# A transformer layer on 128 tiles: waits left out on all engines, and the loop over the tiles written out

**Profile.** How to read it: one execution, slowest core, us unless ns; L and a number is a source line. 1 busy time by engine, 2 the same in 40 slices (tenths; PEclk the granted TensorE clock), 3 DMA queues, 4 the chain that set the end, 5 groups by cost and what they waited for, 6 DMA issues and landing times.

```text
span 3472.6 us, 108599 instructions
## 1 busy us (share of the span) xinstructions
PE 3300.9 (95%) x40908; PEld 2788.4 (80%) x40908; DVE 2462.0 (71%) x5452; ACT 2229.4 (64%) x4737; POOL 1432.4 (41%) x2180
## 2 busy tenths in 40 slices
PE   3799999999999999999999999999999999999997
PEld 2588888888788888888788887888878888888886
DVE  3577777777677767777677776777767777777773
ACT  0366666676666666676666676676666676666764
POOL 0344444444444444444444443444444444444431
PEclk7799999999999999999999999999999999999998
DMA  3000000000000000000000000000000000000000
GB/s 86 20 16 20 26 20 26 20 20 26 21 20 26 20 21 26 20 20 26 21 20 26 20 20 27 20 20 26 20 21 26 20 20 26 20 26 20 20 13 10
DMA packets 83233, 80.60 MB, mean 23 GB/s; under 512 B 11904, under 2 KB 82432, under 8 KB 82688
## 3 DMA queue, kind: packets, MB, share of 16 engines
q1 hardware_dynamic: 82688, 73.30, 7.0%
HBM read 56.49 MB, written 16.78 MB: 21 GB/s over the span
## 4 chain that ended last, share of the span: by engine, by line
PE 41%; issue 32%; POOL 12%; ACT 7%; DVE 7%; SPq 0%; DMA 0%; POOLq 0%; DVEq 0%; ACTq 0%
PE A L372 7%; PE sc L402 5%; POOL kcf L1212 4%; PE B L377 3%; PE A L470 3%; POOL qkf L1212 3%; POOL o_out L1296 3%; PE B L372 3%; DVE qkz L783 3%; PE B L378 3%; PE B L379 3%; PE A L589 2%; ACT pt_c L1064 2%; ACT L1064 2%; PE A L377 2%
## 5 line engine op out<-in xcount | busy, mean ns | idle before, releaser
L1212 POOL TENSOR_TENSOR kcf<-tkc,rope_c 128x256 f32<-128x256 f32 x128 | 124.3, 971 | 699.6 <-DVE tkc L769 699.6
L783 DVE TENSOR_REDUCE qkz<-sc 128x8 f32<-128x1024 f32 x256 | 301.7, 1220 | 50.5 <-PE sc L392 50.5
L1064 ACT ACTIVATE pt_s<-sc 128x512 f32<-128x512 f32 x512 | 264.3, 604 | 114.0 <-PE sc L392 114.0
L783 DVE TENSOR_REDUCE qcz<-sc 128x8 f32<-128x1024 f32 x256 | 300.3, 1215 | 0.0
L1220 POOL TENSOR_TENSOR rstd<-bmv,eps_t 128x1 f32<-128x1 f32 x384 | 84.2, 219 | 453.0 <-DVE bmv L749 453.0
L1064 ACT ACTIVATE pt_c<-sc 128x512 f32<-128x512 f32 x512 | 264.5, 604 | 7.0 <-PE sc L402 5.6
L1212 POOL TENSOR_TENSOR qkf<-tqk,rope_c 128x512 f32<-128x512 f32 x128 | 211.0, 1648 | 130.8 <-DVE tqk L765 130.8
L372 PE MATMUL A<-ident,qkz 128*128 128x128 f32 x1536 | 240.6, 280 | 15.3 <-DVE qkz L832 8.3
L1222 POOL TENSOR_TENSOR rstd<-rstd,mhalf 128x1 f32<-128x1 f32 x384 | 234.3, 610 | 30.1
L1212 POOL TENSOR_TENSOR qcf<-tqc,rope_c 128x256 f32<-128x256 f32 x128 | 93.5, 730 | 356.9 <-DVE tqc L765 356.9
L1021 ACT COPY kt_c<-A 128x512 f32<-128x512 f32 x128 | 74.9, 585 | 236.5 <-PE A L372 236.5
(11 more groups left out here) (231 smaller groups left out, 11676.0 us busy)
## 6 DMA issues: line engine op xcount, KB each, us to landing
rows_in<-in_x SPq DMA_DIRECT2D x128, 128.0 KB, 2.1
xt_f<-in_x_t SPq DMA_DIRECT2D x128, 128.0 KB, 2.1
rows_in<-in_ctx_t SPq DMA_DIRECT2D x128, 128.0 KB, 2.3
out<-o_out SPq DMA_DIRECT2D x128, 128.0 KB, 1.7
pt_s<-in_L_xattn_fc_w SPq DMA_DIRECT2D x1, 1024.0 KB, 4.8
rows_in<-in_L_xattn_fc_w SPq DMA_DIRECT2D x1, 1024.0 KB, 5.5
w_out_s<-in_L_xattn_sa_wo SPq DMA_DIRECT2D x4, 64.0 KB, 5.5
w_out_c<-in_L_xattn_ca_wo SPq DMA_DIRECT2D x4, 64.0 KB, 4.4
```

The lines of the kernel that those rows point to most:

```text
L783: dve.tensor_reduce(out, sc[:, 2 * h:2 * h + 2, :].rearrange("p r (g k) -> p r g k", g=G), AX_X, ALU.max, negate=True).then_inc(signal, 1)
L1064: act.activation(pt[c][:, r, :, :].rearrange("p g q -> p (g q)"), sc[:, r, :], ACT.Exp).then_inc(signal, 1)
L1212: pool.tensor_tensor(out[:, :].rearrange("p (h e) -> p h e", e=HD), t[:, :].rearrange("p (h e) -> p h e", e=HD), rope_c[:, :].unsqueeze(1) ...
```

**Timings so far.**

- median of 3 runs: 3473.52 us (3473.28 to 3475.9)
- the profiled execution, its time / its span: 3474.42 / 3472.6 us
- TensorE (PE): matmuls busy, share of the span: 3300.9 us, 95%
- VectorE (DVE) / ScalarE (ACT) / GpSimd (POOL) busy: 71% / 64% / 41%
- mean granted TensorE clock: 0.979 of full speed
- chain that ended last: PE 41%, issue 32%, POOL 12%, ACT 7%, DVE 7%
- instructions in the profile: 108599
- instruction fetch (two queues): 5.67 and 1.63 MB

**Reference program.**

```python
h = _ln(x, ln1_g, ln1_b)                       # 16 heads of 16 features
q, k, v = h @ sa_wq + sa_bq, h @ sa_wk + sa_bk, h @ sa_wv + sa_bv
x = x + (attn(rope(q * scale), rope(k), v, causal=True) @ sa_wo + sa_bo)
h = _ln(x, ln2_g, ln2_b)
q, k, v = h @ ca_wq + ca_bq, y @ ca_wk + ca_bk, y @ ca_wv + ca_bv
x = x + (attn(rope(q * scale), rope(k), v, causal=False) @ ca_wo + ca_bo)
h = _ln(x, ln3_g, ln3_b)
x = x + (gelu(h @ fc1_w + fc1_b) @ fc2_w + fc2_b)
# then: softmax attention of x over y, tanh of [x, attended] @ trans_W + trans_b, added to x
```

**Change tried.** On every engine, waits are left out where another wait of the program already makes the event certain. Some waits move from helpers into the steps, a few now wait for another event (`y_s` takes over `norm_s` from `project`), and the copy into `dtick` with the wait ahead of it goes. The loop is replaced by 136 slots written out, with constant counts. The order of the steps in a slot stays. Cut to its core:

```diff
-            for i in range(FIRST):
-                for u in range(U):
-                    slot(i, u)
-            with eng.Fori(FIRST, TILES // U - 1) as i:
-                for u in range(U):
-                    slot(i, u)
-            for u in range(U + LAGS):
-                slot(TILES // U - 1 + u // U, u % U)
+            for t in range(TILES + LAGS):
+                slot(t // U, t % U)
...
             def vs(at):
                 if live(at):
-                    pe.wait_ge(s["xt_lo"], n(at))
-                    after(at, (("x3t", 1, -5),), ...)
                     split3_k(B0[:, 0:E], (xt_hi, xt_lo), "sv").then_inc(s["vs"], 1)
...
             def p2s(at):
                 if live(at):
                     pe.wait_ge(s["qtm_s"], n(at))
-                    pe.wait_ge(s["kt_s"], n(at))
-                    after(at, (("exp_c", 4, -1),), (("max_s", 2, 1),))
                     heads(kt["s"][at[1] % NB["kt_s"]], qtm["s"], 2 * HD, False)
...
             def trkc(at):
                 if live(at):
                     pe.wait_ge(s["addkc"], n(at))
-                    after(at, (("x2", 1, 0),), (("qt_s", 1, 3),))
...
             def stats(k, src, at):
                 dve.bn_stats(bst[k - 1][:, :], src).then_inc(s[f"st{k}"], 1)
                 dve.wait_ge(s[f"st{k}"], n(at))
-                need(dve, s["nmr3" if k == 3 else f"var{k}"], n(at, 0))
-                dve.tensor_copy(dtick[:, :], eps_t[:, :])
                 dve.bn_aggr(bmv[k - 1][:, :], bst[k - 1][:, :]).then_inc(s[f"mv{k}"], 1)
...
             def tkc_(at):
                 if live(at):
-                    need(dve, s["coskc"], n(at, 0))
-                    need(dve, s["rotkc"], n(at, 0))
-                    plus_bias(tkc[:, :], B0[:, 0:E], bias_ckv[:, 0:E], s["kvc"], at, s["tkc"])
+                    dve.wait_ge(s["kvc"], n(at))
+                    plus_bias(tkc[:, :], B0[:, 0:E], bias_ckv[:, 0:E], s["tkc"])
...
             def addkc(at):
                 if live(at):
                     dve.wait_ge(s["rotkc"], n(at))
                     dve.wait_ge(s["coskc"], n(at))
-                    need(dve, s["trkc"], n(at, 0))
...
             def coskc(at):
                 if live(at):
                     pool.wait_ge(s["tkc"], n(at))
-                    need(pool, s["addkc"], n(at, 0))
                     cosines(kcf, tkc, E, s["coskc"])
```

More of the change, by code:

```diff
@@ L75, in build @@
         eps_t = sb("eps_t", [P, 1])
-        dtick = sb("dtick", [P, 1])
         wshapes = {"sqk": (KC, 2 * E), "sv": (KC, E), "ckv": (KC, 2 * E), "cq": (KC, E),
@@ L413, in vs @@
                 if live(at):
-                    pe.wait_ge(s["xt_lo"], n(at))
-                    after(at, (("x3t", 1, -5),), (("qt_c", 1, -1),), (("tkc", 1, -1), ("v_c", 1, -1),), (("ot_c", 1, -2),), (("cw", 1, -2),), (("ghia", 1, -4),), (("tqc", 1, -1),), (("v_s", 1, 0),))
                     split3_k(B0[:, 0:E], (xt_hi, xt_lo), "sv").then_inc(s["vs"], 1)
@@ L425, in trk_s @@
                 if live(at):
-                    pe.wait_ge(s["addqk"], n(at))
                     after(at, (("kt_c", 1, -1),), (("x2", 1, -2),), (("qt_s", 1, 1),))
@@ L431, in p1s @@
                 if live(at):
-                    pe.wait_ge(s["qt_s"], n(at))
                     pe.wait_ge(s["kr_s"], n(at))
@@ L439, in trqm_s @@
                 if live(at):
-                    pe.wait_ge(s["max_s"], 2 * n(at))
                     after(at, (("tqk", 1, 2),), (("ghib", 1, -3),))
@@ L453, in pv @@
                 va = vaug[c][at[1] % NB["vaug_" + c]]
-                pe.wait_ge(s["v_" + c], n(at))
                 for r in range(G):
@@ L467, in project @@
             def project(c, at, bank):
-                pe.wait_ge(s["norm_" + c], n(at))
                 for k in range(KC):
@@ L474, in y_s @@
                 if live(at):
-                    after(at, (("ot_s", 1, 1),))
+                    pe.wait_ge(s["norm_s"], n(at))
                     project("s", at, A0)
@@ L491, in trq_c @@
                 if live(at):
-                    pe.wait_ge(s["addqc"], n(at))
                     after(at, (("tkc", 1, 1), ("v_c", 1, 1),))
@@ L499, in p1c @@
                     pe.wait_ge(s["kr_c"], n(at))
-                    after(at, (("exp_s", 4, 2),), (("exp_c", 4, 0),))
                     heads(qt["c"], kr["c"], HD, True).then_inc(s["p1c"], 1)
@@ L511, in p2c @@
                     pe.wait_ge(s["qtm_c"], n(at))
-                    pe.wait_ge(s["kt_c"], n(at))
                     after(at, (("max_s", 2, 3),), (("max_c", 2, 1),))
@@ L523, in y_c @@
                     after(at, (("qt_s", 1, 4),), (("ftan", 1, -3),))
+                    pe.wait_ge(s["norm_c"], n(at))
                     project("c", at, A1)
@@ L532, in f1 @@
             def f1(at, bank, p, signal):
-                last = (at[0], at[1] - 1 + at[1] % M)
-                ph = (last[1] // M) % 2
-                pe.wait_ge(s["h3_lo"], n(last))
+                ph = ((at[1] - 1 + at[1] % M) // M) % 2
                 for cc in range(2):
@@ L595, in trfa @@
                     pe.wait_ge(s["fatt"], n(at))
-                    after(at, (("qtm_c", 1, 5),), (("fexp", 1, 1),))
                     pe.transpose(A1[:, 0:P], fexp[:, :], ident[:, :]).then_inc(s["trfa"], 1)
@@ L600, in fy0 @@
                 if live(at):
-                    pe.wait_ge(s["x3t"], n(at))
                     after(at, (("fatt_t", 1, 1),))
@@ L621, in vcw @@
                 if live(at):
-                    pe.wait_ge(s["ct_lo"], n(at))
                     after(at, (("ghia", 1, -1),), (("tqc", 1, 2),))
@@ L760, in per_head, with scaled_plus_bias, plus_bias @@
                 return ap.rearrange("p (h e) -> p h e", e=HD)
-            def scaled_plus_bias(out, bank, k, bias, ready, at, signal):
-                dve.wait_ge(ready, n(at))
-                dve.wait_ge(s[f"rstd{k}"], n(at))
+            def scaled_plus_bias(out, bank, k, bias, signal):
                 dve.scalar_tensor_tensor(out, bank, rstd[k - 1][:, 0:1], bias, ALU.mult, ALU.add).then_inc(signal, 1)
-            def plus_bias(out, bank, bias, ready, at, signal):
-                dve.wait_ge(ready, n(at))
+            def plus_bias(out, bank, bias, signal):
                 dve.tensor_tensor(out, bank, bias, ALU.add).then_inc(signal, 1)
@@ L777, in rotate, with maxima @@
                                   .broadcast_to([P, nh, 2, HD // 2]), ALU.mult).then_inc(signal, 1)
-            def maxima(c, at, signal):
-                dve.wait_ge(s["p1" + c], n(at))
+            def maxima(c, signal):
                 for h in range(2):
@@ L784, in maxima, with block_t @@
                                       AX_X, ALU.max, negate=True).then_inc(signal, 1)
-            def block_t(c, at, bank):
-                dve.wait_ge(s["pv_" + c], n(at))
+            def block_t(c, bank):
                 dve.transpose(ot[c][:, :, :].rearrange("p h j -> p (h j)"), bank[:, :]).then_inc(s["ot_" + c], 1)
@@ L815, in tqk_ @@
                 if live(at):
-                    need(dve, s["cosqk"], n(at, 0))
-                    need(dve, s["rotqk"], n(at, 0))
-                    scaled_plus_bias(tqk[:, :], A0[:, :], 1, bias_sqk[:, :], s["qk"], at, s["tqk"])
+                    dve.wait_ge(s["qk"], n(at))
+                    dve.wait_ge(s["rstd1"], n(at))
+                    scaled_plus_bias(tqk[:, :], A0[:, :], 1, bias_sqk[:, :], s["tqk"])
             def rotqk(at):
@@ L822, in rotqk @@
                     dve.wait_ge(s["tqk"], n(at))
-                    need(dve, s["addqk"], n(at, 0))
                     rotate(rs_qk[:, :], tqk[:, :], 2 * E, s["rotqk"])
@@ L836, in max_s @@
                 if live(at):
-                    maxima("s", at, s["max_s"])
+                    dve.wait_ge(s["p1s"], n(at))
+                    maxima("s", s["max_s"])
             def ot_s(at):
                 if live(at):
-                    block_t("s", at, A0)
+                    dve.wait_ge(s["pv_s"], n(at))
+                    block_t("s", A0)
             def norm_s(at):
@@ L848, in x1_ @@
                 if live(at):
[L849 to L852, removed]
+                    dve.wait_ge(s["y_s"], n(at))
+                    plus_bias(x1[:, :], A0[:, 0:E], xres_s[at[1] % NB["xres_s"]][:, :], s["x1"])
             def ln2(at):
@@ L861, in x2t_lo_ @@
                     dve.wait_ge(s["x2t_hi"], n(at))
-                    need(dve, s["qc"], n(at, 0))
                     minus_hi(x2t_lo[:, :, :], per_k(A0), x2t_hi[:, :, :], s["x2t_lo"])
@@ L866, in tqc_ @@
                 if live(at):
-                    need(dve, s["cosqc"], n(at, 0))
-                    need(dve, s["rotqc"], n(at, 0))
-                    scaled_plus_bias(tqc[:, :], B0[:, 0:E], 2, bias_cq[:, :], s["qc"], at, s["tqc"])
+                    dve.wait_ge(s["qc"], n(at))
+                    dve.wait_ge(s["rstd2"], n(at))
+                    scaled_plus_bias(tqc[:, :], B0[:, 0:E], 2, bias_cq[:, :], s["tqc"])
             def rotqc(at):
@@ L873, in rotqc @@
```

(68 more changed lines are left out.)

21 lines of the change are left out of this document (removed).

**Effect.** Run time went down by 1.7%.

| | before | after |
|---|---|---|
| median | 3473.46 us (3473.28 to 3475.90, 4 runs) | 3413.86 us (3412.69 to 3414.40, 4 runs) |
| ratio after / before | | 0.9826, 95% interval 0.9809 to 0.9843 |
| span of the profiled execution | 3472.6 us | 3411.6 us |

A forecast was written before the change was run, and what follows sets the result against it. The prediction took TensorE, busy 95% of the span, to bound the kernel. From 3473.5 us it took off 33 us for the loop's turns and 15 us for the waits, giving 3425 us, range 3392 to 3442.

The forecast's parts named there:

- The turns cost 6.60 us each: At the loop's turn, results come 32.22 us apart instead of 25.62; five turns, 33 us, all gone in straight code.
- Counts from registers: Within the loop body, counts taken from registers cost nothing; writing them as constants should not shorten a tile.
- The waits left out: Waits on events already past; only their issue time can be saved, most of it hidden behind queued matmuls.
- The waits bring 15 us: Leaving waits out saves an estimated 0.12 us a tile, 15 us over 128 tiles; nothing to 0.4 us possible.
- the two rows from which the 0.12 was estimated: Profile rows: 0.17 us issue at second self-attention score weight loads; 0.3 us cross-attention key transposes wait for VectorE.
- the 0.17 us of issue: Per tile, ahead of the second self-attention score product's weight loads, which lose two of three waits; shows savable issue time.
- The 0.3 us that the key's transposes wait for VectorE: Cross-attention key transposes' wait, 41.6 us in all, may shrink a little as VectorE and GpSimd steps lose waits.
- The way to the other side: Straight code's fetch stalls every 16 tiles and at two old borders, 6.6 us each: 3487 us; slower had chance 0.02.
- The small copies on VectorE: The small VectorE copies that the change removes are off the path; no saving was counted for them.

**Why the prediction was right, and where its reasons were wrong.**

The main cause of the measured 59.6 us is two separate things: the loop's five turns, 31.2 us (the kernel with the loop alone written out took 3442.16 us against 3473.35 for the kernel before), and two VectorE steps whose wait for a matmul came last behind waits for old events, about 26 us (with only those two steps changed on top of the written-out loop, by leaving five waits out or by turning their order, it took 3417.90 and 3417.00 us against 3474.69 on the same chip, that is 56.8 and 57.7 us less than before, where the written-out loop alone gave 31.2).

**The turns cost 6.60 us each, 33 us in all, and they go.** Right: 31.2 us measured. What a turn is made of shows in the trace before. TensorE's branch back (`L240` is the loop's line) is recorded with 3.50 to 3.64 us at each of the five turns and with 0.083 us the sixth time, when the loop is left (count, then ns min/median/max):

```profile
L240 PEldq COMPARE_BRANCH  x6: 83/3538/3639, 875.4 to 2957.1; - x6
```

In the window 872 to 880 us, around the first turn, these instruction fetches were under way (queue, packets, MB, share), nine packets, where the kernel with the loop alone written out has one in the same window:

```profile
q14 instruction: 7, 0.06, 2.3%
q8 instruction: 2, 0.03, 1.9%
```

TensorE stands 3.17 us on issue there and then has a granted clock of 0.51 of full speed from 879.0 to 885.5 us, the level of 1.2 GHz. Measured against the same steps in an undisturbed tile, the 6.60 us of this turn are 0.7 us ahead of the stop, where TensorE waits 0.69 us for ScalarE, 3.3 us at the stop and 2.6 us behind it, until the clock is back. With the loop put back into the changed kernel all four computing engines stand on issue at the turn, each for 2 to 3 us, and TensorE stands a second time in the middle of a product. The page "Runtime: NRT & Kernel Launch" of the Trainium skill, section "Instruction fetch mechanics", says that a taken branch to a place outside the instructions at hand forces a fetch before execution goes on. The trace of before agrees: TensorE's branch takes 3.50 us or more when it is taken and 0.083 us when it is not, and fetches crowd around it.

**Counts from registers cost nothing inside the body.** Right: with the loop alone written out a tile takes 25.61 us, as before.

**The waits left out are of events already past, so only their issue time can be saved.** Half right. Events already past did not cost anything as such: with all of them kept and only written behind the wait for the matmul, the kernel took 3417.00 us, as with them left out. What they cost, written ahead, is that the wait for the matmul, which is not past, became an instruction of its own, and VectorE's step began 0.136 us behind the matmul's end instead of 0.038.

**The waits bring 15 us, 0.12 us a tile, with nothing to 0.4 us possible.** Within the bounds, but mis-sized: 0.22 us a tile, 27 us. That it fell inside owes something to luck, for the bounds were wide, and of the two rows from which the 0.12 was estimated one gave nothing.

**They bring it where TensorE issues groups of short matmuls; the 0.17 us of issue ahead of the weight loads of the second self-attention score product is the sign.** This step failed. With the loop written out and TensorE's waits alone left out a tile stayed at 25.61 us, and the gap stayed at 0.17 us although the product went from three waits to one. The gap was not made by its waits. It lies in the weight loads alone: the matmuls of that product show no idle time ahead of them.

**The 0.3 us that the key's transposes wait for VectorE may shrink a little, since steps behind them lose waits.** One of the two right places, for the wrong reason: the wait fell by 0.08 us a tile, from 41.6 to 31.5 us in all. But the hand-offs between VectorE and GpSimd on the way there, which lost waits too, did not become shorter (0.079 us before and after, and 0.090 to 0.104). It was the hand-off from the matmul to `tkc`, the VectorE step that adds the key's bias (0.136 to 0.038 us), and, not foreseen, that to `x1`, the first residual on VectorE (0.137 to 0.038), whose transposes TensorE issues soon after. Each gave about 0.1 us of the tile. TensorE's listed wait for `x1` was 3.0 us in all, six times; the step was on the path all the same, as its part in the gain shows. The wait was covered: the transposes ahead are shown as busy until 1304.47 us, though those of `x1` begin at 1304.38, 0.15 us behind `x1`'s end (with the loop alone written out).

**The way to the other side: straight code stalls once in 16 tiles, as the turn does, and the time is 3487 us.** It did not: in the profile of the loop written out five single intervals are 0.3 to 0.4 us long beyond the rest, in that after three are 0.3 us. Nor did straight code fetch more: its two instruction queues moved 5.46 and 1.35 MB with all waits kept, the loop 5.67 and 1.63 MB.

**The small copies on VectorE are off the path.** Right: with the loop put back and the copies kept a tile takes 25.40 us, against 25.39 after.

The measured 3413.9 us lie 11 us below the forecast of 3425 and inside its range of 3392 to 3442, because the larger term, the turns, was read from the trace and right, and the smaller one, the waits, was set 12 us too low. The chain that ended last was no guide: its share of issue, 32% before, was still 33% in the kernel in which the loop was written out and the order of waits turned in two steps, which had all but 2 or 3 us of the gain, and 3% after.

What stays open: which of the remaining waits of VectorE, ScalarE and GpSimd bring the last 3 us or so (beside the two steps, the changed kernel gains 0.02 us a tile ahead of the cross-attention query product, and loses 0.01 of it again at `kcz`), and why the turns grew from 6.6 to 9.0 us (44.9 / 5) when the body lost its waits. Where they grew is known: TensorE's stops on issue rose from 15.6 to 26.9 us over the five turns. Two VectorE steps of the changed kernel still have their late wait last: `x2`, the second residual, starts 0.108 us behind its matmul, and `kcz`, the finished key, 0.104 us behind `kcf`, the part of it that GpSimd makes. No run turned these.

**What to carry to other kernels.**

Where a VectorE step on the path that sets the pace waits for several events, write the wait for the event that comes last first: here this alone, in two steps and with no wait removed, was worth 0.19 us a tile, as much as leaving the waits out. Look for such steps not by the waits listed but by the distance from one engine's end to the next one's start: 0.14 us was the sign, 0.04 us what could be had. A loop's turn is priced by the interval across it, not by the gap on the bounding engine: 6.6 us here for a gap of 3.2 us, since the granted clock had fallen to half for 6.8 us.

**What was not expected of the hardware.**

On VectorE the order of waits that are all satisfied but one changed the start of a step by 0.1 us: in these steps the wait written first stood on the step itself, and a later one became a separate instruction of up to 50 ns. On TensorE separate waits were free, although they are recorded with 51 ns each: 1536 fewer of them left the tile at 25.61 us. TensorE's branch at the end of the loop's body took 3.50 to 3.64 us when taken and 0.083 us when not. A loop with fewer instructions in its body had dearer turns, 9.0 us (44.9 / 5) instead of 6.6.
